# Delta rule's beginning: zero fills between units, norms and keys in another order, and beta multiplied into the masks by GpSimd

### Which function is being tuned?

```python
# x is layer-normed first; q, k, v go through a causal convolution with 4 taps
beta = sigmoid(x @ b_w.T)                       # one number per token and head
alpha = exp(-exp(A_log) * softplus(x @ a_w.T + dt_bias))
def step(S, inp):
    q_t, k_t, v_t, beta_t, alpha_t = inp
    S = S * alpha_t[..., None, None]
    kv = einsum('bhk,bhkv->bhv', k_t, S)
    S = S + einsum('bhk,bhv->bhkv', k_t, (v_t - kv) * beta_t[..., None])
    o_t = einsum('bhk,bhkv->bhv', q_t, S)
    return S, o_t
o = o * rsqrt(mean(o * o) + eps) * norm_w * silu(z)
x = x + o @ out_w.T
```

### What was edited?

The zero fills leave the place ahead of unit 0's sums and are put, one each, behind the gammas of units 0 to 3. The masks are multiplied with beta by GpSimd (`fades`, two new products a unit, made one unit ahead), so that VectorE's four products per tile, each with a per-partition beta, become one product for the whole tile. The order of the opening is rewritten on TensorE, ScalarE and VectorE: turns (transposes) of the third and fourth group and keys of units 0 to 2 go ahead of later gates, and the transposes of the groups 2 and 3 take other banks.

```diff
@@ -147,6 +147,7 @@
     k.gate_rows = k.small[:, 0:8, :].rearrange("p a b -> p (a b)").rearrange("p (n h s) -> p n h s", n=2, h=HEADS)
     k.gate_cols = [k.big_b[0:16, n, :] for n in (3, 5)]
     k.gamma = k.big_a[0:T, 1, :]
+    k.fade_i = p3(k.big_a[0:T, 5, :])
     k.gam_s, k.gam_i = p3(k.big_a[0:T, 2, :]), p3(k.big_a[0:T, 3, :])
     k.qT, k.kT = ([k.big_b[:, n, :] for n in pair] for pair in ((0, 6), (1, 4)))
     k.vT, k.zT = (k.big_b[:, n, :] for n in (2, 3))
@@ -162,10 +163,11 @@
     k.Dn = [later[0:T, n * B * T:(n + 1) * B * T].rearrange("p (s t) -> p s t", s=B) for n in range(2)]
     at, pieces = 0, []
     for n in (HALF * BLOCK, BLOCK * BLOCK, BLOCK * BLOCK, HALF * BLOCK, HALF * BLOCK, HALF * BLOCK, BLOCK * BLOCK,
-              HALF * BLOCK * BLOCK, 4 * KD * 128):
+              HALF * BLOCK * BLOCK, 4 * KD * 128, GT):
         pieces.append(k.w12[:, :, :, :].rearrange("p a b c -> p (a b c)")[:, at:at + n])
         at += n
-    k.B_half, k.A_full, k.C_full, k.Z_half, k.E_half, k.Et_half, k.TIn, k.pair_tmp, vz_w = pieces
+    k.B_half, k.A_full, k.C_full, k.Z_half, k.E_half, k.Et_half, k.TIn, k.pair_tmp, vz_w, fade = pieces
+    k.fade_s = p3(fade[0:T, :])
     k.N0 = [late1[0:T, n * GT:(n + 1) * GT] for n in range(RINGS)]
     k.QG = [late1[0:T, (RINGS + n) * GT:(RINGS + n + 1) * GT] for n in range(RINGS)]
     vz_w = vz_w.rearrange("p (n c) -> p n c", n=2)
@@ -293,7 +295,7 @@
 
 
 def turn_banks(g):
-    return ((3, 4), (5, 0))[g % 2]
+    return (5, 0) if g == 1 else (3, 4)
 
 
 def gate_bank(g):
@@ -366,8 +368,8 @@
 
     pe.wait_ge(s["xn"], g + 1)
     if g >= 2:
-        pe.wait_ge(s["lnT_act"], g - 1)
-        pe.wait_ge(s["lnT_dve"], g - 1)
+        pe.wait_ge(s["lnT_act"], (1, 3)[g - 2])
+        pe.wait_ge(s["lnT_dve"], (1, 3)[g - 2])
     for c in range(KD):
         for j in range(G):
             ins = pe.transpose(k.ps[:, turn_banks(g)[c], j * T:(j + 1) * T], start_xn(k, g)[:, j, c * 128:(c + 1) * 128], k.ident[0:T, 0:T])
@@ -378,8 +380,9 @@
 
     if g == 0:
         pe.wait_ge(s["c_ba"], 48)
-    pe.wait_ge(s["lnT_act"], g + 1)
-    pe.wait_ge(s["lnT_dve"], g + 1)
+    turned = g + 1 if g < 2 else NG
+    pe.wait_ge(s["lnT_act"], turned)
+    pe.wait_ge(s["lnT_dve"], turned)
     for c in range(KD):
         ins = pe.matmul(k.ps[0:16, gate_bank(g), 0:GT], k.ba_w[:, c, :], k.gdn_xT[:, g, c, :], start=(c == 0), stop=(c == KD - 1))
     ins.then_inc(s["ba"], 1)
@@ -641,21 +644,33 @@
             ins.then_inc(s["out"], 1)
 
     pe.wait_ge(s["c_ident"], 16)
-    for g in (0, 1):
-        start_pe_turn(pe, k, s, g)
-        start_pe_gates(pe, k, s, g)
+    start_pe_turn(pe, k, s, 0)
+    start_pe_gates(pe, k, s, 0)
+    start_pe_turn(pe, k, s, 1)
     keys(0, 0)
+    start_pe_turn(pe, k, s, 2)
+    start_pe_gates(pe, k, s, 1)
+    keys(0, 2)
     start_pe_tokens(pe, k, s, 0)
     start_pe_tokens(pe, k, s, 1)
-    keys(0, 2)
-    for g in (2, 3):
-        start_pe_turn(pe, k, s, g)
-        start_pe_gates(pe, k, s, g)
+    start_pe_turn(pe, k, s, 3)
+    keys(1, 0)
+    keys(0, 4)
+    start_pe_gates(pe, k, s, 2)
     pe.wait_ge(s["c_gdn"], 112)
     keys(0, 3)
+    keys(1, 2)
+    start_pe_gates(pe, k, s, 3)
     start_pe_tokens(pe, k, s, 2)
     start_pe_tokens(pe, k, s, 3)
-    for a in range(1, AHEAD + 1):
+    keys(1, 3)
+    keys(0, 10)
+    keys(1, 4)
+    keys(2, 0)
+    keys(1, 10)
+    keys(2, 2)
+    keys(2, 3)
+    for a in range(3, AHEAD + 1):
         for slot in (4, 0, 3, 10, 2):
             if slot in (4, 10):
                 keys(a - 1, slot)
@@ -742,19 +757,27 @@
 
     act.wait_ge(s["c_ba"], 48)
     act.activation(k.decay[:, :], k.decay[:, :], ACT.Exp).then_inc(s["setup_act"], 1)
-    for g in (0, 1):
-        start_act_copy(act, k, s, g)
-        start_act_gates(act, k, s, g)
+    start_act_copy(act, k, s, 0)
+    start_act_gates(act, k, s, 0)
+    start_act_copy(act, k, s, 1)
     act.wait_ge(s["c_gdn"], 112)
     keys(0, 0)
+    start_act_copy(act, k, s, 2)
+    start_act_gates(act, k, s, 1)
+    keys(0, 2)
     start_act_soft_plus(act, k, s, 0)
-    keys(0, 2)
-    for g in (2, 3):
-        start_act_copy(act, k, s, g)
-        start_act_gates(act, k, s, g)
+    keys(1, 0)
+    start_act_copy(act, k, s, 3)
+    start_act_gates(act, k, s, 2)
     keys(0, 3)
+    keys(1, 2)
+    start_act_gates(act, k, s, 3)
+    keys(1, 3)
+    keys(2, 0)
     start_act_soft_plus(act, k, s, 1)
-    for a in range(1, AHEAD):
+    keys(2, 2)
+    keys(2, 3)
+    for a in range(3, AHEAD):
         for slot in (0, 3, 2):
             keys(a, slot)
     act.wait_ge(s["n2_eye"], 1)
@@ -786,7 +809,7 @@
                 dve.wait_ge(s[done], at + i)
 
     def keys(a, slot):
-        h, g = a // NG, a % NG
+        h = a // NG
         k_bank, q_bank = key_banks(a)
         kT, qT = key_tiles(k, a)
         if slot == 2:
@@ -800,19 +823,13 @@
                 dve.wait_ge(s["Mt_ps"], a - RINGS + 1)
                 old = (a - RINGS) // NG
                 dve.wait_ge(s[f"nd_w{old % 2}"], 256 * (old // 2 + 1))
-            for j, c in enumerate(PER_SEQ):
-                ins = dve.scalar_tensor_tensor(k.N0[a % RINGS][:, c], ps[0:T, k_bank, c], k.beta_decay[:, 0, h, g, j:j + 1],
-                                               k.gam_s[:, j, :], ALU.mult, ALU.mult)
-            ins.then_inc(s["N0"], 1)
+            dve.tensor_tensor(p3(k.N0[a % RINGS]), p3(ps[0:T, k_bank, 0:GT]), k.gam_s, ALU.mult).then_inc(s["N0"], 1)
         elif slot == 10:
             dve.wait_ge(s["kq"], a + 1)
             dve.wait_ge(s["gam"], nth(a, 2, 1))
             if a >= RINGS:
                 dve.wait_ge(s["O"], a - RINGS + 1)
-            for j, c in enumerate(PER_SEQ):
-                ins = dve.scalar_tensor_tensor(k.QG[a % RINGS][:, c], ps[0:T, q_bank, c], k.beta_decay[:, 0, h, g, j:j + 1],
-                                               k.gam_i[:, j, :], ALU.mult, ALU.mult)
-            ins.then_inc(s["QG"], 1)
+            dve.tensor_tensor(p3(k.QG[a % RINGS]), p3(ps[0:T, q_bank, 0:GT]), k.gam_i, ALU.mult).then_inc(s["QG"], 1)
 
     def values(f, slot):
         h = f // NG
@@ -869,15 +886,16 @@
         start_dve_stats(dve, k, s, g)
         start_dve_scale(dve, k, s, g - 1)
     start_dve_scale(dve, k, s, NG - 1)
-    start_dve_gate_in(dve, k, s, 0)
     dve.wait_ge(s["c_gdn"], 112)
     keys(0, 2)
+    start_dve_gate_in(dve, k, s, 0)
+    keys(0, 3)
     start_dve_gate_out(dve, k, s, 0)
-    keys(0, 3)
-    start_dve_gate_in(dve, k, s, 1)
     for a in range(1, AHEAD + 1):
         for slot in (2, 4, 3, 10):
-            if a == 1 and slot == 10:
+            if a == 2 and slot == 2:
+                start_dve_gate_in(dve, k, s, 1)
+            elif a == 2 and slot == 4:
                 start_dve_gate_out(dve, k, s, 1)
             if slot in (4, 10):
                 keys(a - 1, slot)
@@ -926,13 +944,25 @@
         pool.tensor_tensor(k.soft[:, :, :], k.before[:, :].unsqueeze(1).to_broadcast([T, G, T]),
                            k.beta_decay[:, 1, h, g, :].unsqueeze(2).to_broadcast([T, G, T]), ALU.mult).then_inc(s["cum"], 1)
 
+    def fades(a):
+
+        h, g = a // NG, a % NG
+        if a < NG:
+            pool.wait_ge(s["gates"], 4 * (a // 2 + 1))
+        if a:
+            pool.wait_ge(s["gam"], 2 * a)
+        beta = k.beta_decay[:, 0, h, g, :].unsqueeze(2).to_broadcast([T, G, T])
+        for tile, mask in ((k.fade_s, k.minus_strict), (k.fade_i, k.upto)):
+            pool.tensor_tensor(tile, mask[:, :].unsqueeze(1).to_broadcast([T, G, T]), beta, ALU.mult).then_inc(s["faded"], 1)
+
     def gammas(a):
         pool.wait_ge(s["gamma"], a + 1)
+        pool.wait_ge(s["faded"], 2 * a + 2)
         if a:
             pool.wait_ge(s["N0"], a)
             pool.wait_ge(s["QG"], a)
-        pool.tensor_tensor(k.gam_s, p3(k.gamma), k.minus_strict[:, :].unsqueeze(1).to_broadcast([T, G, T]), ALU.mult).then_inc(s["gam"], 1)
-        pool.tensor_tensor(k.gam_i, p3(k.gamma), k.upto[:, :].unsqueeze(1).to_broadcast([T, G, T]), ALU.mult).then_inc(s["gam"], 1)
+        pool.tensor_tensor(k.gam_s, p3(k.gamma), k.fade_s, ALU.mult).then_inc(s["gam"], 1)
+        pool.tensor_tensor(k.gam_i, p3(k.gamma), k.fade_i, ALU.mult).then_inc(s["gam"], 1)
 
     def root(u):
         pool.wait_ge(s["o_var"], u + 1)
@@ -940,13 +970,15 @@
 
     for g in range(NG):
         start_pool_root(pool, k, s, g)
-    for tile in (k.DT[0], k.DT[1], k.Dn[0], k.Dn[1]):
-        pool.memset(tile, 0.0).then_inc(s["zeros"], 1)
     pool.wait_ge(s["c_gdn"], 112)
     sums(0)
+    fades(0)
     for a in range(AHEAD):
         sums(a + 1)
         gammas(a)
+        fades(a + 1)
+        if a < 4:
+            pool.memset((k.DT[0], k.DT[1], k.Dn[0], k.Dn[1])[a], 0.0).then_inc(s["zeros"], 1)
     for u in range(UNITS):
         h2 = head_due(u, 2)
         if u and is_unit(u + AHEAD):
@@ -959,6 +991,8 @@
             gammas(u + AHEAD)
         if h2 is not None:
             join(pool, k, s, h2, 2)
+        if is_unit(u + AHEAD + 1):
```

(3 more changed lines are left out.)

### What does the profiler show before the change?

One profiled execution on the slowest core, in us unless ns is written; L12 is line 12 of the kernel. 1 busy time (PEld: TensorE's weight loads), 2 busy tenths in 40 slices (PEclk: granted clock), 3 DMA queues, 4 the chain that ended last, 5 costly groups with the idle time before them and its releaser, 6 DMA issues.

```text
span 2055.6 us, 38347 instructions
## 1 busy us (share of the span) xinstructions
PE 1940.4 (94%) x14432; PEld 1229.4 (60%) x14432; DVE 1125.3 (55%) x3165; ACT 690.2 (34%) x1720; POOL 624.3 (30%) x647
## 2 busy tenths in 40 slices
PE   6699999999888999998999899999999999999999
PEld 3467777777666666665445666666645545545545
DVE  6988888888646676776765566666720010100100
ACT  3134434443334555553001355555521110111100
POOL 3333333233104666663000166666610000000000
PEclk9899999999999999999999999999999999999999
DMA  5121211112103011010000000000030000000000
GB/s 173 27 27 22 33 19 29 27 22 28 16 12 115 24 35 31 28 32 10 0 0 0 10 18 27 19 27 19 11 164 0 9 0 0 10 0 0 10 0 9
DMA packets 126071, 53.73 MB, mean 26 GB/s; under 512 B 108744, under 2 KB 117824, under 8 KB 125120
## 3 DMA queue, kind: packets, MB, share of 16 engines
q1 hardware_dynamic: 125888, 51.27, 10.0%
HBM read 45.38 MB, written 5.85 MB: 25 GB/s over the span
## 4 chain that ended last, share of the span: by engine, by line
PE 78%; DVE 13%; issue 4%; ACT 2%; POOL 2%; DMA 1%; SPq 0%; DVEq 0%; ACTq 0%; POOLq 0%
PE ps L2158 19%; PE ps L515 6%; PE ps L1284 5%; PE ps L2120 5%; PE ps L1815 4%; PE ps L1306 4%; PE ps L1340 4%; PE ps L1361 3%; PE ps L1322 3%; PE ps L578 3%; PE ps L2168 3%; PE ps L639 2%; DVE big_b L783 2%; PE ps L1419 1%; PE ps L1293 1%
## 5 line engine op out<-in xcount | busy, mean ns | idle before, releaser
L1730 POOL TENSOR_TENSOR h_w<-h_w 125x336 int32<-125x336 int32 x384 | 337.7, 909 | 224.6 <-ACT h_w L1508 224.6
L1611 DVE CUSTOM_DVE_ANT_0 h_w<-ps,h_w 112x375 f32<-112x375 f32 x512 | 263.6, 544 | 1.3 <-PE ps L1284 1.2
L783 DVE SCALAR_TENSOR_TENSOR big_b<-ps,taps,big_b 128x444 f32<-128x444 f32 (+2 forms) x288 | 194.0, 674 | 24.9 <-ACT big_b L707 10.6
L1508 ACT ACTIVATE h_w<-ps 125x336 f32<-125x336 f32 x512 | 197.9, 468 | 20.7 <-PE ps L1306 20.7
L2158 PE MATMUL ps<-big_a,h_w 128*128 128x448 f32 x512 | 193.5, 540 | 3.4 <-DVE big_a L2135 3.4
L2158 PE MATMUL ps<-big_b,h_w 128*128 128x448 f32 x512 | 193.5, 540 | 0.7 <-ACT big_b L2183 0.7
L2206 DVE TENSOR_TENSOR xn<-ps,w_s 112x512 f32<-112x512 f32 x8 | 5.5, 691 | 293.7 <-PE ps L2168 293.7
L2158 PEld LDWEIGHTS ps<-big_a,h_w 128*128 128x128 f32 x512 | 96.9, 190 | 99.9 <-issue 93.7
L249 POOL TENSOR_TENSOR rstd<-var_eps,minus_half 112x4 f32<-112x4 f32 x12 | 12.1, 1012 | 472.7 <-DVE var_eps L236 472.7
L2158 PEld LDWEIGHTS ps<-big_b,h_w 128*128 128x128 f32 x512 | 97.0, 190 | 95.6 <-issue 93.7
L1306 PEld LDWEIGHTS ps<-h_w 32*125 32x125 f32 x3072 | 96.0, 183 | 61.1 <-issue 60.3
(11 more groups left out here) (230 smaller groups left out, 3383.4 us busy)
## 6 DMA issues: line engine op xcount, KB each, us to landing
h_w<-in_h SPq DMA_DIRECT2D x2, 4096.0 KB, 17.1
kq_w<-in_ctxT SPq DMA_DIRECT2D x16, 375.0 KB, 3.1
h_w<-in_ctxT SPq DMA_DIRECT2D x16, 375.0 KB, 3.3
h_w<-in_mask SPq DMA_DIRECT2D x16, 164.1 KB, 3.4
kq_w<-in_kq_w SPq DMA_DIRECT2D x8, 256.0 KB, 3.1
w<-in_vz_w SPq DMA_DIRECT2D x8, 256.0 KB, 3.2
blocks<-h_w SPq DMA_DIRECT2D x128, 12.2 KB
expert_w<-in_expert_w SPq DMA_DIRECT2D x1, 2048.0 KB
```

The lines of the kernel that those rows point to most:

```text
L783: dve.scalar_tensor_tensor(p3(dst)[:, :, i:], p3(ps[:, bank, 0:GT])[:, :, 0:T - i], k.taps[:, h, n, TAPS - 1 - i:TAPS - i], p3(dst)[:, :, ...
L1508: act.activation(k.PTx[(4 * Q + r) % RING], ps[0:CK, turned_bank(Q, r), 0:NC * T], ACT.Exp).then_inc(s["exp"], 1)
L1611: dve.tensor_tensor_reduce(k.masked[r % 2], ps[0:T, score_bank(Q, r), 0:S2], k.mask_add[n % 2], -1.0, 3.0e38, ALU.add, ALU.min, k.neg_max[ ...
L1730: pool.tensor_tensor(P.bitcast(I32), P.bitcast(I32), k.mask_I[n % 2], ALU.mult).then_inc(s["weights"], 1)
```

### What were the times without the change?

| what | value |
|---|---|
| median of 3 runs | 2059.28 us (2058.68 to 2061.82) |
| the profiled execution, its own time | 2056.9 us |
| its span in the profile | 2055.6 us |
| busy: PE, DVE, ACT, POOL | 94%, 55%, 34%, 30% of the span |
| 60 to 80 us: PE, DVE, ACT, POOL busy | 14.98, 17.86, 4.48, 9.34 of 20 us |
| 80 to 100 us: the same | 8.40, 18.94, 1.70, 4.47 of 20 us, granted clock 0.67 |
| 100 to 120 us: the same | 17.15, 14.35, 4.62, 4.88 of 20 us, granted clock 0.83 |
| 400 to 500 us: the same | 98.27, 86.94, 40.28, 35.72 of 100 us |
| scaling of the third group in the opening norms (L325, 4 instructions, from 15.31 us) | 1.38 us |
| GpSimd's masked sum source (L926), one instruction | 0.93 us |

### Did it help?

New time over old: 0.9974, so close to no change.

| kernel | median us | lowest to highest | runs |
|---|---|---|---|
| before | 2059.62 | 2056.89 to 2061.82 | 8 |
| changed | 2054.51 | 2052.40 to 2056.02 | 8 |

The ratio is 0.9974, with a 95% interval of 0.9963 to 0.9985: the change makes the kernel 5.1 us, a quarter of a per cent, faster. The profiled execution of the changed kernel took 2056.02 us, the highest of its eight times; its span is 2054.7 us. The one of before took 2056.9, the lowest of its eight. So the two spans are only 0.9 us apart.

A forecast was written before the change was run, and what follows sets the result against it. VectorE was taken to bound the kernel ahead of 135 us, a nearly full TensorE behind it. A net 2 us gained up to 135 us plus about 5 us behind made 7 us: 2052.3 us, range 2044.5 to 2059.5 us.

The forecast's parts named there:

- first step: Opening norms: moving the fills frees 4.2 us of scaling, but little arrives; GpSimd's second masked product starts about 1 us later.
- second step: Unit loop, 40 to 74 us: GpSimd's work of 7.2 us a unit exceeds the 6.66 us loop, losing about 2 us.
- third step: From 74 to 135 us: VectorE binds, and nine products, each 0.45 us shorter, give 4 us.
- strongest way to a slower kernel: GpSimd slows VectorE's SBUF work, comes late with roots and gammas: 2065 us; slower by over 0.2% had chance 0.10.
- last step: Units behind 135 us: VectorE, freed of 0.9 us a unit, returns about 5 of TensorE's 11.4 us of waits.

### Why was the prediction right, and which of its steps were not?

The time forecast was 2052.3 us, 7 us less than the 2059.28 us that three runs of before had given; measured were 2054.51 us, 5.1 us less than the 2059.62 us of eight runs. The direction was right, and the sum came near. Most of its terms did not come near.

**The main cause of the outcome is the new opening.** With the new order and the moved zero fills alone, beta left to VectorE, the kernel took 2053.78 us, as fast as the whole change; with the fills moved alone 2056.68 us, and with the beta products alone 2056.28 us. The gains don't add: 5.6 us for the opening and 3.1 for the beta products, against 5 for both. In the traces the beta products cost 3.7 us on top of the new opening, up to TensorE's transposes of the values at about 141 us.

**The first step, that of the opening norms, failed.** It said that of the 4.2 us which the scaling gains little would arrive, as the later gates end where they did, near 47 us. The scaling did fall from 5.62 to 1.38 us (all four zero fills had lain on it, from 16.54 to 23.25 us, and not two as the forecast has it). Of the first half of the gates the forecast was right: counted from the first transposes it ended at 16.8 us, and at 16.7 before. But the second half came 2.9 us earlier than in the first trace of before, at 32.0 us in place of 34.9, and 5.0 us earlier than in a second trace. TensorE is given keys of units 0 and 1 in between, and VectorE reaches the second gates with less ahead of it: behind its last wait it has one convolution there (2.1 us), where before it had two and unit 0's first masked product (5.0 us). What I had not read from the profile at all is the granted clock: before, TensorE stood idle for 2.85 us ahead of the third group's gate matmuls (3.54 us in the second trace), the granted clock of 25 to 35 us was between the two levels of 1.2 and 2.4 GHz on average, and in the second trace 0.50 for 30 to 35 us; four of these matmuls took 2.65 to 3.15 us, and 1.66 at the full clock. They are on the chain that ended last. In the changed kernel TensorE idles 1.12 us there, the clock is 1.00, and they take 1.66 us. That also explains why single traces mislead here: two traces of the kernel before are 4.3 us apart at 141 us, of which 3.8 us are slower TensorE work on the chain; those of the changed kernel are 0.1 us apart. The Trainium skill ("TensorE: Matmul & The Clock Gate", "What's actually happening") says that the gate holds the array at 1.2 GHz by default and that recent activity releases it, and that where the switch falls varies from run to run; the traces agree, with 1.66 and 3.15 us for the same four matmuls.

**The second step, a loss of about 2 us in the loop of the units ahead of 74 us, had its list mis-sized, its loss about right, and the outcome wrong.** It gave GpSimd 2.3 us for the two new products of a unit and 7.2 us for its whole list with a fill. One new product takes 0.93 us, as the source of the running sums does: both have one input that is a mask and one that is a column broadcast, while the product of two full tiles takes 1.14. So the list is 6.6 us, and the last two periods of units ahead of the rows of inverses were 6.6 and 6.9 us in place of 6.66. The list does bind: with the new opening alone the rows begin 58.4 us after the first transposes, with the beta products on top 60.3 us, a loss of 1.9 us. But against the kernel before the rows began 3.1 us earlier, not later, as the new opening alone brings them 5.0 us forward, a gain that the forecast put at nothing.

**The third step, four us from nine shorter products between 74 and 135 us, failed**, and the mechanism that ate them was the one that the forecast named as its strongest way to a slower kernel: GpSimd slowing VectorE's two-operand work in SBUF. The products did shrink, from 1.05 to 0.61 us. But from the rows' start to 141 us the changed kernel needed 2.2 us more than before (69.7 and 67.5 us), not 4 less. GpSimd's new products lay on VectorE's two-operand products in SBUF: a row of 25 elements took 0.66 us in place of 0.20, the second product of the join 2.37 in place of 1.68. And 0.9 us of two shorter products ahead of the join went into a wait for a DMA (1.40 us in place of 0.44), which starts when the rows end: the join began 6.7 us behind the rows' last copy before, and 6.8 in the changed kernel. With GpSimd's new products held back in three places (head 0's rows, the join, the first rows of head 1) the kernel took 2050.58 us, 3.9 us less than the changed one, and the mark at 141 us came 3.4 us earlier. Even so the stretch took 66.1 us, only 1.4 us less than before, so the forecast 4 us were too many without the overlap too; the wait for the DMA was 1.72 us there. The Trainium skill ("SBUF — State Buffer", "Who interferes with whom") has a rule on this: a VectorE instruction with two SBUF inputs contends with a GpSimd instruction that reads SBUF, and one with at most one SBUF input outside the two-port modes does not. The traces agree: the products above took 1.4 and 3.3 times as long, and the convolution steps, which read one input from PSUM, took 2.08 to 2.10 us for three under GpSimd's products as without them.

**The last step, 5 us of TensorE's 11.4 us of waits in the later units, was too large by more than threefold.** The waits for the masked transposes stayed at 5.7 us, those for the convolutions went from 5.7 to 4.2. A head takes 66.51 us in place of 66.76, and between 141 and 542 us the changed kernel gains 1.2 us. VectorE's freed 0.9 us a unit lies mostly where TensorE doesn't wait for it: TensorE has 98 us of work in 100 there.

So the forecast came near by luck: a gain of the opening that it left out stood in for two gains that it had too large. The traces add up to 5.0 us gained by the opening, 1.9 lost in the units' loop, 2.2 lost between the rows' start and 141 us, and 1.2 gained behind: 2.1 us against the first trace of before, which is the trace of the fastest of its eight runs. Against the second trace the changed kernel is 6.5 us ahead at 542 us; the medians, 5.1 us apart, lie between. Its way to a slower kernel doesn't add up either: with 2 us for each of four fill turns and 0.2 us for each of 28 units it comes to some 2071 us, not 2065.

What stays open: the profiled run of the kernel with the products held apart took 1509.3 us behind the mark at 542 us, where the others took 1512.7 to 1513.6. Nothing that was changed lies there, and one trace can't tell what it was. The medians that give 3.9 us are of five and eight runs that each spread over some 3.7 us, so the 3.4 us of the marks are the firmer number. The same kernel is 3.2 us ahead of the one with the new opening alone by the medians, and only 0.8 at 542 us by the traces; that gap is not explained. How much of the 5.1 us is the clock alone was not measured by itself.

### What carries over to other kernels?

When work is handed from a busy engine to an idle one, ask not only whether the idle engine has the time, but on which of the busy engine's instructions the new ones will lie: moved behind three waits, the same GpSimd work was rid of 3.4 us of delay that it had caused. Read the granted clock of the stretch ahead of any TensorE work on the chain, and fill a gap ahead of it with work that is due anyhow: here it cut four matmuls from 2.65 to 3.15 us down to 1.66 us, and two traces then agreed within 0.1 us at 141 us (the times of the whole kernel still spread over 3.6 us). Before reading a gain of a few us from two traces, look where each lies among the times of its own kernel; a second trace of the kernel before moved a mark by 4.3 us.

### What did the runs show of the hardware?

- The same four gate matmuls took 1.66 to 3.15 us from run to run and from order to order, with granted clocks of 0.50 to 1.00 around them. Ahead of the third group's stood an idle time of 2.85 us (they took 2.65 us) and 3.54 us (3.15), of 1.88 us with the beta products alone (2.76) and with the fills moved alone (2.39), and of 1.12 us in the new order (1.66).
- GpSimd's zero fill of 1792 elements a partition takes 1.59 us, and VectorE's scaling of SBUF tiles all but stands still under it: four instructions under 5.5 us of fills took 5.62 us in place of 1.38, and a copy under one fill 1.60 us in place of 0.38.
- The overlap costs both sides: a GpSimd product of 0.93 us took 2.16 us on the join's first large product, which took 2.43; the second, of the same shape, took 1.59 us with nothing of GpSimd's on it.
- One GpSimd product over 448 columns takes 0.93 us with both inputs broadcast along an axis, and 1.14 us with two full tiles.
